# Moving the first projections of the decoder layers ahead of the barrier behind the attention part

## The chip, the cores and the metric

The kernel runs on the 8 cores of one Trainium2 chip, in two dies of four. Each core works on two sequences of its own and the cores exchange nothing. The time is device microseconds from the start to the end of the slowest core. Each core has five queues of instructions: TensorE (PE), VectorE (DVE), ScalarE (ACT), GpSimd (POOL) and SyncE (SP, which here only starts DMAs). They wait for each other by semaphores.

## The reference

Per sequence of 256 tokens with 128 channels:

```
x = x + attention(layernorm(x))                    # 16 heads of 8, banded mask
x = x + (self attention + cross attention)(layernorm(x), ctx)
h = layernorm(x)
for i in range(6):
    h = local_attention_layer(shift_tokens(h), Wqkv[i], q_scale[i], k_scale[i], Wo[i]) + h
    h = ffn_layer(shift_tokens(h), ln_g[i], ln_b[i], W1[i], b1[i], W2[i], b2[i]) + h
x = x + h

shift_tokens(t): channels 64 to 127 are taken from the token before
local_attention_layer: q, k, v = x @ Wqkv; q and k divided by their norm, times a scale per channel,
    rotated with position tables; windows of 32 tokens see themselves and the window before; softmax; @ Wo
```

Everything is float32. The projections to q and k are taken in three products of rounded parts.

## The kernel before

The program has three blocks, one behind the other, and a barrier of all five queues stands between two blocks: none goes on before all have come to its end.

**The attention part** (`attention_blocks`) computes both attentions of the two sequences in 40 units, two heads each, of which units 36 to 39 are the cross attention of sequence 1. Each queue has its own loop over the units. A unit on TensorE is: scores into one of two pairs of PSUM banks, the transposing of the exponentials of the unit before (`turn`), the subtraction of the row maximum (`shift`, cross units), and every second time the products with the values (`mix`). VectorE finds the maxima, ScalarE takes the exponentials and copies the transposed ones out. The slots in the two score banks are dealt out by the table `slots`, with other work placed behind a unit by `behind`: the bias sums of the FFN of layer 0 (`sum_bias`) behind unit 37. Behind unit 39 VectorE copies the last outputs and shifts the tokens of sequence 0 (`shift_tokens`) as the input of the layers. GpSimd prepares the weights and tables of layer 0 early on and has nothing else to do in this part.

**The layers** (`transformer_layers`) work on items, one layer of one sequence: 6 layers by 2 sequences, 12 items. For an item the q and k projections come in 8 pieces m = 0 to 7, k and q in turn, for a quad of four heads each. Piece m goes through all engines:

- TensorE: `project`, six matmuls of 256 columns (lines 1739 to 1741), into one of two buffers of `p_qk`
- ScalarE: `square` (line 1288); VectorE: `scale`, two products with the position tables (1510, 1511), which free the buffer
- GpSimd: `add_halves` (1164) and `rotate` (1174); TensorE: `sum_squares` (1783); ScalarE, once per two pieces: `invert_norms` (1298, 1300)
- VectorE: `lay` (1521), the rotated piece times the inverse norm; then DMAs bring it into pairs of heads, for k from SyncE (`pair_keys`), for q from ScalarE's queue (`pair_queries`, 1280)
- TensorE: `scores` for a quad (1820, 1828) once its pairs have landed; VectorE: the maximum (`highest`, 1532); and so on

The order on each queue is written out by hand: a **prologue** for item 0 and the beginning of item 1, and then a loop in which item it is attended, item it - 1 goes through its FFN and item it + 1 is projected. The prologue also ends the attention part for sequence 1 (`turn_last_outputs` 1749, `divide_last` 1558 to 1565, `turn_last_normed`, `project_last`, `add_last`, `norm_last` 1587, `turn_last_tokens`, `shift_last`), and copies transposed windows of the input (`turn_windows`, `copy_windows`). SyncE starts it with the load of the weights of layer 1 into `raw`, which ScalarE reads in `round_next_weights(1)` behind the second exponential of item 0.

**The end** (`add_and_store`) transposes, adds and stores.

## Time and profile before

| | us |
|---|---|
| median of 3 runs (lowest, highest) | 633.09 (630.89, 633.59) |
| the profiled execution | 634.36 |
| its span on the slowest core, core 6 | 632.5 |
| spans of the 8 cores | 623.5 to 632.5 |
| core 6: PE, DVE, ACT, POOL busy in its span | 584.2, 448.6, 372.4, 329.8 |

The span is the time from the first to the last instruction of a core. "Busy" counts instructions that compute; DMA issues, branches and waits are not in it. The clock is that which the chip granted TensorE, as a share of full speed. A name such as `f_pqk` is a tile: `a_` of the attention part, `f_` of the layers, `t_` shared.

### The profile page before, as it was taken

The page shows a single profiled execution, that of the slowest core. Times are in us where ns is not written, and L with a number is a line of the kernel's source. Part 1 is how long each engine was busy: PE and PEld are TensorE (multiplying, and loading weights), DVE is VectorE, ACT ScalarE, POOL GpSimd, SP SyncE. Part 2 cuts the span into 40 slices and gives each one's busy share as a digit, 9 for nine tenths or more (in the row PEclk, how much of TensorE's full clock was granted, in tenths as well). Part 3 has the DMA queues.
Part 4 walks back from the last instruction along what each step waited for, and adds up shares of the span by engine and source line. Part 5 has one row for each costly group of instructions (what it writes and reads, how often), then busy time and mean ns, then how long its engine had stood idle before and what let it go on. Part 6 is the DMA issues. An engine that isn't in the chain of part 4 may idle for free. (4 is left out here: it accounts for less than half of the span.)

```text
span 632.5 us, 14625 instructions; the slowest of 8 cores (623.5 to 632.5 us)
## 1 busy us (share of the span) xinstructions
PE 584.2 (92%) x5470; PEld 461.1 (73%) x5470; DVE 448.6 (71%) x904; ACT 372.4 (59%) x730; POOL 329.8 (52%) x314
## 2 busy tenths in 40 slices
PE   8998998978999998979989999899998999999875
PEld 6666675666778787867868788687887878778653
DVE  4577755739895786867869678686786868868622
ACT  3576766636663746637557574666847657475512
POOL 2360000009594772957937777287763977549300
PEclk9799999998899999979999999999999999999997
DMA  8300000015222045130261303513045230402200
GB/s 204 101 3 1 2 2 1 1 36 194 79 67 68 2 114 193 50 85 2 68 238 33 103 1 96 211 42 94 1 117 190 51 86 15 119 3 68 67 1 17
DMA packets 33061, 44.65 MB, mean 71 GB/s; under 512 B 5344, under 2 KB 31968, under 8 KB 32224
## 3 DMA queue, kind: packets, MB, share of 16 engines
q1 hardware_dynamic: 19168, 31.13, 17.4%
q10 hardware_dynamic: 13824, 12.59, 6.0%
q8 instruction: 44, 0.72, 0.5%
q14 instruction: 25, 0.20, 0.1%
HBM read 18.27 MB, written 0.26 MB: 29 GB/s over the span
## 5 line engine op out<-in xcount | busy, mean ns | idle before, releaser
L1164 POOL TENSOR_TENSOR f_sqs<-f_sq 128x256 f32<-128x256 f32 x96 | 78.5, 823 | 150.1 <-ACT f_sq L1288 148.8
L1174 POOL TENSOR_TENSOR f_rot<-f_up,f_vp 128x512 f32<-128x512 f32 x96 | 130.4, 1369 | 19.1 <-DVE f_laid_k L1521 18.7
L1884 PE MATMUL f_plast<-t_y_t,t_w_vo 128*128 128x256 f32 x384 | 90.4, 380 | 0.8 <-ACT t_y_t L1336 0.8
L1181 POOL TENSOR_TENSOR f_prob<-f_prob,f_rden 128x512 f32<-128x512 f32 x48 | 52.5, 1096 | 69.7 <-DVE f_rden L1543 69.7
L1510 DVE TENSOR_TENSOR f_up<-f_pqk,t_straight 128x512 f32<-128x512 f32 x96 | 65.6, 684 | 28.1 <-ACT f_sq L1288 15.3
L1884 PEld LDWEIGHTS f_plast<-t_y_t,t_w_vo 128*128 128x128 f32 x384 | 72.7, 190 | 11.2 <-ACT t_y_t L1336 1.4
L1288 ACT ACTIVATE f_sq<-f_pqk 128x512 f32<-128x512 f32 x96 | 57.1, 596 | 40.0 <-PE f_pqk L1741 36.3
L1739 PE MATMUL f_pqk<-f_xs_hi,t_wqk_hi 128*128 128x256 f32 x192 | 64.4, 336 | 1.1 <-DVE f_vp L1511 1.0
L1511 DVE TENSOR_TENSOR f_vp<-f_pqk,t_crossed 128x512 f32<-128x512 f32 x96 | 65.1, 678 | 0.0
L1783 PE MATMUL f_plast<-f_sqs,t_head_ones 128*128 128x256 f32 x192 | 58.3, 396 | 2.1 <-POOL f_sqs L1164 2.0
L1322 ACT ACTIVATE f_prob<-f_pscore 128x512 f32<-128x512 f32 x48 | 28.8, 599 | 48.0 <-PE f_pscore L1837 47.8
L1866 PE MATMUL f_pscore<-f_prob_t,t_xw 64*128 64x256 f32 x384 | 54.4, 401 | 2.7 <-DVE t_y_t L1550 2.7
L515 ACT ACTIVATE a_prob<-a_ps,a_negmax 128x128 f32<-128x128 f32 (+1 forms) x128 | 47.1, 427 | 16.3 <-DVE a_negmax L669 10.9
L1740 PE MATMUL f_pqk<-f_xs_lo,t_wqk_hi 128*128 128x256 f32 x192 | 54.6, 284 | 0.0
L1521 DVE SCALAR_TENSOR_TENSOR f_laid_k<-f_rn,f_rot 128x512 f32<-128x512 f32 x48 | 42.6, 888 | 16.8 <-ACT f_rn L1300 9.5
L1741 PE MATMUL f_pqk<-f_xs_hi,t_wqk_lo 128*128 128x256 f32 x192 | 54.5, 284 | 0.0
L1828 PE MATMUL f_pscore<-t_k_pairs,t_q_pairs 128*32 128x128 f32 x1536 | 52.1, 279 | 0.0
L1532 DVE TENSOR_REDUCE f_negmax<-f_pscore 128x8 fp32r<-128x512 f32 x48 | 33.1, 689 | 23.8 <-PE f_pscore L1828 23.4
L1866 PEld LDWEIGHTS f_pscore<-f_prob_t,t_xw 64*128 64x128 f32 x384 | 34.0, 186 | 16.1 <-issue 8.0
L1739 PEld LDWEIGHTS f_pqk<-f_xs_hi,t_wqk_hi 128*128 128x128 f32 x192 | 36.5, 190 | 11.7 <-DVE f_vp L1511 7.3
L1828 PEld LDWEIGHTS f_pscore<-t_k_pairs,t_q_pairs 128*32 128x32 f32 x1536 | 43.9, 114 | 0.8
L1538 DVE TENSOR_REDUCE f_den<-f_prob 128x8 f32<-128x512 f32 x48 | 32.5, 678 | 12.7 <-ACT f_prob L1322 12.5
(199 smaller groups left out, 1249.7 us busy)
## 6 DMA issues: line engine op xcount, KB each, us to landing
t_raw<-w_layers SPq DMA_DIRECT2D x6, 2632.0 KB, 11.1
t_k_pairs<-f_laid_k SPq DMA_DIRECT2D x192, 64.0 KB, 2.1
t_q_pairs<-f_laid_q ACTq DMA_DIRECT2D x96, 128.0 KB, 2.2
a_w<-w_attn SPq DMA_DIRECT2D x1, 576.0 KB, 5.1
t_trig<-consts SPq DMA_DIRECT2D x1, 512.0 KB, 6.4
a_x<-x SPq DMA_DIRECT2D x2, 128.0 KB, 3.2
out<-stream SPq DMA_DIRECT2D x1, 256.0 KB, 2.3
a_w<-w_attn SPq DMA_DIRECT2D x1, 196.0 KB, 4.2
```

The source lines that it names most:

```text
L1164: nc.gpsimd.tensor_tensor(out=sqs[:, m % 2], in0=sq[:, m % 2, 0], in1=sq[:, m % 2, 1], op=ALU.add)\
L1174: nc.gpsimd.tensor_tensor(out=rot[:, k % 3], in0=up[:, m % 2], in1=vp[:, m % 2, ::-1, :], op=ALU.add).then_inc(rotated, 1)
L1288: nc.scalar.activation(sq[:, m % 2].rearrange("p a n -> p (a n)"), p_qk[:, m % 2, :], ACT.Square)\
L1510: nc.vector.tensor_tensor(out=up[:, m % 2], in0=src, in1=straight[:, slot, t], op=ALU.mult)
L1511: nc.vector.tensor_tensor(out=vp[:, m % 2], in0=src, in1=crossed[:, slot, t], op=ALU.mult).then_inc(scaled, 1)
L1739: nc.tensor.matmul(out, hi, xs_hi[:], start=True, stop=False)
L1740: nc.tensor.matmul(out, hi, xs_lo[:], start=False, stop=False)
L1741: last = nc.tensor.matmul(out, lo, xs_hi[:], start=False, stop=True)
L1783: nc.tensor.matmul(p_norm[:, t * T:(t + 1) * T], head_ones[:], sqs[:, m % 2, :], start=True, stop=True)\
L1828: last = nc.tensor.matmul(p_score[32 * c:32 * c + 32, j % 2, to].rearrange("p (h k) -> p h k", h=2), q_pairs[:, j, pair, at:at + WINDOW], ...
L1866: last = nc.tensor.matmul(out.rearrange("p (j a n) -> p j a n", j=QUADS, a=2), xw[keys, it % 2, w if odd else w + 2, :], prob_t[keys, :, 2 ...
L1884: last = nc.tensor.matmul(p_att, w_vo[:, layer_of(it) % 2, head, :], y_t[:, head, :], start=(head == 0), stop=(head == HEADS - 1))
```

## The change

Three pieces of work for sequence 0, layer 0, go from the prologue into the last units of the attention part: the projections m = 0, 1, 2 on TensorE, the squares of 0 and 1 on ScalarE, the products with the tables of 0 and 1 on VectorE, and the sums of halves and rotations of 0 and 1 on GpSimd. With them go the rounding and splitting of the input (`round_first`, `split_first`). The token shift of sequence 0 moves from the end of VectorE's part to unit 37. The bias sums move from behind unit 37 to the very end, and with them VectorE's preparation of the FFN weights from unit 37 to behind unit 39. The prologue begins with the square of piece 2 and is written in a new order: the first scores stand ahead of the last tokens' transposing, which gets a place in `p_turn`.

To share buffers over the barrier, the PSUM banks become one set (`tiles.banks`), in which `p_score` and `p_qk` take a bank each of two pairs, and `sq`, `sqs`, `up`, `vp`, `rot`, `xs_hi` and `xs_lo` are laid over tiles of the attention part that are no longer read.

```diff
-              27: ("weights", 1), 29: ("cross", 1), 37: ("bias", 0)}
+              27: ("weights", 1), 29: ("cross", 1), 39: ("bias", 0)}
...
+            for m in range(2):
+                pool.wait_ge(t_layer.squared, m + 1)
+                add_square_halves(nc, t_layer, m)
+                pool.wait_ge(t_layer.scaled, m + 1)
+                rotate_projection(nc, t_layer, m)
...
             for u in range(UNITS):
+                if u == UNITS - 2:
+                    split_first()
...
+                if u == UNITS - 3:
+                    dve.wait_ge(h_set, 5)
+                    shift_tokens(nc, t_layer.xs[:, 0, FRONT:FRONT + T], t_layer.x[:, 0, :]).then_inc(t_layer.shifted_in, 1)
+                if u >= UNITS - 2:
+                    scale_first(u - UNITS + 2)
...
-            copy_out(UNITS - 1)
+            dve.wait_ge(t_layer.w_in, 16)
+            take_ffn_weights(nc, t_layer, 0)
             copy_outputs(3)
-            dve.wait_ge(h_set, 5)
-            shift_tokens(nc, t_layer.xs[:, 0, FRONT:FRONT + T], t_layer.x[:, 0, :]).then_inc(t_layer.shifted_in, 1)
+            take_ffn_bias(nc, dve, t_layer, 0, slot_of("bias", 0)[:, 0, :])
...
+            scores(UNITS - 1)
+            project_first(1)
+            turn(UNITS - 2)
+            shift(UNITS - 1)
+            mix(UNITS - 4)
+            turn(UNITS - 1)
+            pe.wait_ge(t_layer.scaled, 1)
+            project_first(2)
             mix(UNITS - 2)
+            free_slot("bias", 0)
+            sum_bias(nc, t_layer, slot_of("bias", 0)[:, 0, :])
```

**TensorE, the end of the attention part.** Before, from the scores of unit 38 on (`ps` the banks, `kc_tiles` the keys of the cross attention, `prob` exponentials, `negmax` maxima, `vc_a` values):

```order
L813 MATMUL a_ps<-a_kc_tiles,t_xw 128x256
L850 MATMUL a_ps<-t_ident,a_prob 128x128 [waits a_turned_v,a_turned_a,a_exped]
L850 MATMUL a_ps<-t_ident,a_prob 128x128 x3
L838 MATMUL a_ps<-a_negmax,t_ident_r 128x512 [waits a_maxed]
L813 MATMUL a_ps<-a_kc_tiles,t_xw 128x256 [waits a_context_set,a_queries_set,t_b1_set]
L813 MATMUL a_ps<-a_kc_tiles,t_xw 128x256
L884 MATMUL a_ps<-a_prob_t,a_vc_a 32x128 [waits a_turned_v,a_turned_a]
L884 MATMUL a_ps<-a_prob_t,a_vc_a 32x128 x15
```

Now:

```order
L908 MATMUL t_ps<-a_kc_tiles,t_xw 128x256
L269 MATMUL t_ps<-t_xs_hi,t_wqk_hi 128x256 [waits t_lo_split,t_lo_made,a_exped]
L270 MATMUL t_ps<-t_xs_lo,t_wqk_hi 128x256
L271 MATMUL t_ps<-t_xs_hi,t_wqk_lo 128x256
L269 MATMUL t_ps<-t_xs_hi,t_wqk_hi 128x256
L270 MATMUL t_ps<-t_xs_lo,t_wqk_hi 128x256
L271 MATMUL t_ps<-t_xs_hi,t_wqk_lo 128x256
L945 MATMUL t_ps<-t_ident,a_prob 128x128 [waits a_turned_v,a_turned_a,a_exped]
L945 MATMUL t_ps<-t_ident,a_prob 128x128 x3
L933 MATMUL t_ps<-a_negmax,t_ident_r 128x512 [waits a_maxed]
L908 MATMUL t_ps<-a_kc_tiles,t_xw 128x256 [waits a_context_set,a_queries_set,a_exped]
L908 MATMUL t_ps<-a_kc_tiles,t_xw 128x256
```

The six matmuls of the first projection stand between the scores of unit 38 and the transposing of unit 37; a second six follow the scores of unit 39, a third the transposing of unit 39.

**VectorE, from the last maximum to the first layings.** Before:

```order
L625 COPY t_y_t<-a_ps 128x512 [waits a_mixed]
L193 COPY t_xs<-t_x 64x256 [waits a_h_set]
L194 COPY t_xs<-t_x 64x255
L289 UNCONDITIONAL_BRANCH
L1489 UNCONDITIONAL_BRANCH [waits barrier_Pool_Activation_PE_DVE_SP_release]
L1492 MEMSET f_xs 64x1
L1493 MEMSET f_eps 128x1
L1498 TENSOR_TENSOR f_xs_lo<-t_xs,f_xs_hi 128x256 [waits f_hi_split,t_pads_set]
L1558 RECIPROCAL t_y_t<-f_pturn 128x64 [waits f_last_turned]
```

Now:

```order
L299 COPY t_vec<-t_raw 128x16 [waits t_w_in]
L300 COPY t_w<-t_raw 128x384
L301 TENSOR_SCALAR t_w<-t_raw 128x768
L704 COPY t_y_t<-t_ps 128x512 [waits a_mixed]
L309 TENSOR_TENSOR t_b<-t_ps,t_raw 128x6 [waits t_b1_sum]
L343 UNCONDITIONAL_BRANCH
L1583 UNCONDITIONAL_BRANCH [waits barrier_Pool_Activation_PE_DVE_SP_release]
L1586 MEMSET f_xs 64x1
L1587 MEMSET f_eps 128x1
L282 TENSOR_TENSOR t_v_attn<-t_ps,t_straight 128x512 [waits t_rotated,t_squared,t_pads_set]
L283 TENSOR_TENSOR t_v_attn<-t_ps,t_crossed 128x512
L1650 RECIPROCAL t_y_t<-t_ps 128x64 [waits f_last_turned]
```

The token shift and the split have left the places on both sides of the barrier; the FFN weights and the bias stand ahead of it, and behind it the products of piece 2 come ahead of the division.

**ScalarE, behind the barrier.** Now, from the first instruction of the layers on (`f_rn` inverse norms, `t_w_attn` squares, `t_xw` windows):

```order
L276 ACTIVATE t_w_attn<-t_ps 128x512 [waits t_halves_sum,t_projected,t_pads_set]
L1395 ACTIVATE f_rn<-t_ps 128x512 [waits f_summed]
L1397 ACTIVATE f_rn<-f_rn 128x512 [waits f_logged]
L276 ACTIVATE t_w_attn<-t_ps 128x512 [waits t_halves_sum,t_projected]
L1438 ACTIVATE t_y_t<-t_ps,t_y_t 128x256 [waits f_last_on_sum]
L1410 COPY t_xw<-t_ps 128x512 [waits f_xw_sum]
L276 ACTIVATE t_w_attn<-t_ps 128x512 [waits t_halves_sum,t_projected]
```

Before, the rounding and the squares of pieces 0 and 1 stood first and the first inversion behind the square of piece 2. Now it stands ahead of the square of piece 3, and that of piece 4 behind the copy of the first windows.

## Rows read from the trace of the kernel before

**Rows 1.** Spans and mean granted clock of the cores: the slowest.
```profile
core 6: 632.5 us, clock 0.970
```

**Rows 2.** Busy us (instructions) by stage, core 6: PE, PEld, DVE, ACT, POOL, clock, DMA.
```profile
138.50:164.50 26.00, 21.74 (x172) 17.64 (x172) 22.89 (x42) 12.64 (x25) 17.12 (x16) 0.74 0.53 170
164.50:195.50 31.00, 29.80 (x262) 23.74 (x254) 25.10 (x39) 19.71 (x34) 26.41 (x22) 1.00 0.24 65
195.50:632.50 437.00, 407.65 (x3897) 331.16 (x3896) 317.15 (x575) 256.11 (x449) 266.18 (x252) 0.98 0.26 76
```

**Rows 3.** Timeline, TensorE, end of attention part: start, us, operation, [idle before <-releaser].
```profile
127.10 1.40 PE L242 MATMUL a_ps<-t_raw 128*128 128x1 f32 x12
...
130.32 0.48 PE L838 MATMUL a_ps<-a_negmax,t_ident_r 128*128 128x512 f32 x1 [0.42 <-DVE a_negmax L699]
...
134.48 0.66 PE L850 MATMUL a_ps<-t_ident,a_prob 128*128 128x128 f32 x4 [1.00 <-ACT a_prob L546]
135.81 1.08 PE L884 MATMUL a_ps<-a_prob_t,a_vc_a 128*32 128x128 f32 x32 [0.68 <-ACT a_prob_t L508]
138.73 1.09 PE L1749 MATMUL f_pturn<-t_ident,t_y_t 128*128 128x128 f32 x8 [1.84 <-DVE f_eps L1493]
```

**Rows 4.** Timeline, VectorE, around the barrier.
```profile
136.96 0.69 DVE L625 COPY t_y_t<-a_ps 128x512 f32<-128x512 f32 x1 [4.50 <-PE a_ps L884]
137.57 0.28 DVE L193 COPY t_xs<-t_x 64x256 f32<-64x256 f32 x1
137.85 0.29 DVE L194 COPY t_xs<-t_x 64x255 f32<-64x255 f32 x1
138.50 0.06 DVE L1492 MEMSET f_xs<- 64x1 f32 x1 [0.35 <-PEq L289]
```

**Rows 5.** Groups by line, VectorE, 138.4 to 164.5: operation, count, busy us, mean ns.
```profile
L1510 DVE TENSOR_TENSOR f_up<-f_pqk,t_straight 128x512 f32<-128x512 f32 x8 | 5.5, 682 | 1.4 <-ACT f_sq L1288 1.2
...
L1521 DVE SCALAR_TENSOR_TENSOR f_laid_q<-f_rn,f_rot 128x512 f32<-128x512 f32 x4 | 3.3, 824 | 0.0
```

**Rows 6.** Timeline, VectorE, prologue.
```profile
139.22 0.43 DVE L1498 TENSOR_TENSOR f_xs_lo<-t_xs,f_xs_hi 128x256 fp32r<-128x256 f32 x1 [0.54 <-ACT f_xs_hi L1271]
...
141.76 0.69 DVE L1510 TENSOR_TENSOR f_up<-f_pqk,t_straight 128x512 f32<-128x512 f32 x1
...
142.97 0.69 DVE L1510 TENSOR_TENSOR f_up<-f_pqk,t_straight 128x512 f32<-128x512 f32 x1
...
145.50 0.69 DVE L1510 TENSOR_TENSOR f_up<-f_pqk,t_straight 128x512 f32<-128x512 f32 x1 [1.24 <-ACT f_sq L1288]
...
160.48 1.00 DVE L193 COPY t_xs<-t_x 64x256 f32<-64x256 f32 x1 [0.27 <-ACT t_x L1354]
...
162.42 0.68 DVE L1521 SCALAR_TENSOR_TENSOR f_laid_q<-f_rn,f_rot 128x512 f32<-128x512 f32 x1
```

**Rows 7.** Groups by line, GpSimd, 138.4 to 165: busy us, mean ns, idle before.
```profile
L1174 POOL TENSOR_TENSOR f_rot<-f_up,f_vp 128x512 f32<-128x512 f32 x8 | 11.7, 1469 | 1.9 <-DVE f_laid_k L1521 1.8 <-DVE f_vp L1511 0.2
L1164 POOL TENSOR_TENSOR f_sqs<-f_sq 128x256 f32<-128x256 f32 x8 | 5.8, 728 | 99.8 <-ACT f_sq L1288 99.8
```

**Rows 8.** Timeline, TensorE, prologue: a projection's start, its follower, the last scores.
```profile
147.03 0.36 PE L1739 MATMUL f_pqk<-f_xs_hi,t_wqk_hi 128*128 128x256 f32 x1
...
147.82 0.59 PE L1783 MATMUL f_plast<-f_sqs,t_head_ones 128*128 128x256 f32 x2
...
168.01 0.40 PE L1820 MATMUL f_pscore<-t_mask,t_ident_b 128*32 128x256 bf16 x8
```

**Rows 9.** DMA issues, 138 to 150: count, KB each, median us to landing.
```profile
t_raw<-w_layers SPq DMA_DIRECT2D x1, 2632.0 KB, 11.9
t_k_pairs<-f_laid_k SPq DMA_DIRECT2D x4, 64.0 KB, 2.4
t_q_pairs<-f_laid_q ACTq DMA_DIRECT2D x1, 128.0 KB, 2.1
```

**Rows 10.** Timeline, ScalarE's queue: the last issues of the prologue.
```profile
163.14 1.67 ACTq L1280 DMA_DIRECT2D t_q_pairs<-f_laid_q  x2
```

More of the change, by code:

```diff
@@ L1163, in add_halves @@
                     pool.wait_ge(summed, k - 1)
-                nc.gpsimd.tensor_tensor(out=sqs[:, m % 2], in0=sq[:, m % 2, 0], in1=sq[:, m % 2, 1], op=ALU.add)\
-                    .then_inc(halves_sum, 1)
+                add_square_halves(nc, tiles, m)
             def rotate(n, m):
@@ L1173, in rotate @@
                     pool.wait_ge(laid, k - 2)
-                nc.gpsimd.tensor_tensor(out=rot[:, k % 3], in0=up[:, m % 2], in1=vp[:, m % 2, ::-1, :],
-                                        op=ALU.add).then_inc(rotated, 1)
+                rotate_projection(nc, tiles, k)
             def normalise(it, u):
@@ L1734, in project @@
                     pe.wait_ge(scaled, k - 1)
-                for ab in range(2):
-                    at_w = ((t * QUADS + j) * 2 + ab) * P
-                    hi, lo = wqk_hi[:, slot, at_w:at_w + P], wqk_lo[:, slot, at_w:at_w + P]
-                    out = p_qk[:, m % 2, ab * T:(ab + 1) * T]
-                    nc.tensor.matmul(out, hi, xs_hi[:], start=True, stop=False)
-                    nc.tensor.matmul(out, hi, xs_lo[:], start=False, stop=False)
-                    last = nc.tensor.matmul(out, lo, xs_hi[:], start=False, stop=True)
-                last.then_inc(projected, 1)
+                multiply_inputs(nc, tiles, slot, m)
             def turn_last_outputs():
@@ L1931, in _ @@
             scores(0, 3)
+            pe.wait_ge(last_x_set, 1)
             turn_probs(0, 0)
```

257 lines of the change are left out of this document (149 added, 108 removed).

## Prediction

> **What bounds the kernel now.** I read the spans of the cores first [rows 1]. Core 6 ends last, at 632.5 us. Its profiled execution took 634.36 us, so 1.86 us lie outside the span, and the median of the runs, 633.1, is 1.3 us under it. I forecast a difference in microseconds on this execution and take it from the median.
>
> Then I read busy time by stage [rows 2]. The edit lives at the end of the attention part (up to 138.5) and in the prologue of the layers (138.5 to 164.5). Behind them the order of work is that of before. TensorE is 29.8 of 31.0 us busy from 164.5 to 195.5 and 93% busy in the 437 us after, so that part can neither absorb nor add much: if it starts earlier, it ends earlier by as much. The prologue looks different. TensorE's granted clock is 0.74 of full there, ScalarE is busy 12.6 us (its DMA issues not counted), GpSimd 17.1, and VectorE 22.9 of 26.0 us. VectorE sets the prologue's length, and the gain has to be read from its row, not from TensorE's.
>
> **1. The end of the attention part.** TensorE's last units are short of work [rows 3]: behind the bias sums of 127.10 it waits 0.42 us for a maximum, 1.00 us for an exponential and 0.68 us for a copy, 2.1 us together. Its last product ends at 136.89. Only then does VectorE copy the outputs and shift the tokens (136.96 to 138.14), and the first work behind the barrier shows at 138.50 [rows 4]. TensorE starts the layers at 138.73.
>
> The change puts three projections there. One is six matmuls; the one that starts at 147.03 has its follower at 147.82 [rows 8], 0.79 us, so three cost 2.4 us. The bias sums (1.4 us) only move from behind unit 37 to the very end. So 2.4 us go against 2.1 us of gaps. The two squares on ScalarE, the four rotated products on VectorE (2.4 us) and the two sums and two rotations on GpSimd (2 x (0.73 + 1.47) = 4.4 us [rows 7]) meet engines that are idle here: VectorE waited 4.50 us before its last copy [rows 4], and GpSimd had 99.8 us without work in front of its first sum [rows 7]. TensorE would end at 136.9 + 0.3 = 137.2. What VectorE still does behind that is the addition of the bias, about 0.2 us, in place of 1.18 us. The exit moves from 138.14 to 137.4. **Term: -0.7 us.** Bounds: if 1.0 us of the gaps stays, since exponentials now queue behind squares on ScalarE, +0.3. If units 38 and 39 gain on top, because the bias sums no longer stand ahead of them, -1.3.
>
> Here a rule is weighed. The row: in the prologue, with GpSimd at work, the first copy of the token shift takes 1.00 us [rows 6]. The same copy took 0.28 us at 137.57, with GpSimd idle [rows 4]. The Trainium skill (SBUF — State Buffer, section Who interferes with whom) says that VectorE and GpSimd share a pair of ports, which copies, scalings and operations with two SBUF inputs on VectorE can hold, one engine blocking the other for a whole instruction. The trace agrees, by 0.72 us on that copy. The rule speaks against this change: the three operations on FFN weights, which ran on VectorE with GpSimd idle, now come right behind the second products, just as GpSimd starts its second rotation. By the rule they wait up to one rotation, 1.5 us, and end near 135.9; by the row of the undisturbed copy, near 134.4. The outputs can be copied only at about 135.7, so the sum is the same by either within 0.2 us.
>
> **2. VectorE's work in the prologue.** Gone are two pairs of products out of eight [rows 5] and the split of the inputs. Two first products stand 1.21 us apart (141.76 and 142.97), and the split takes 0.43 us [rows 6]. 2 x 1.21 + 0.43 = 2.85, all of it on the engine that bounds. **Term: -2.85 us.** It can be less only if VectorE waits where it worked, which is the next term. The maximum of the first scores now stands ahead of the last layings instead of behind them; that costs nothing in itself.
>
> **3. VectorE's gaps in the prologue.** Of 3.1 us idle before [rows 2], 0.54 us stood at the entry, 1.24 us before the third products, waiting for a square, and 0.27 us before the last tokens' shift [rows 6]. Now the entry waits for the square of projection 2, 0.6 us: as before. The 1.24 us go, since projection 2 is already computed at the entry. The 0.27 us go, since a maximum stands ahead of that shift. About 0.5 us comes back before the products of projection 4: its square now stands on ScalarE behind the copy of the first windows, and that behind TensorE's turning of the last sequence's outputs, which waits for VectorE's own division. **Term: -1.0 us**, bounds +0.5 (the pairing below makes a new gap) and -2.2 (most gaps close).
>
> Stretched operations I leave as they are: four layings of queries take 3.3 us where the undisturbed ones take 0.68 each [rows 5, 6], and that copy loses 0.7 us. The same operations meet the same GpSimd work. Either way by 1.2 us; it is in the range.
>
> **4. What is late next.** The scores need the pairs. Those of the queries are issued by ScalarE, the last at 163.14 in 1.67 us [rows 10], and land 2.1 us later [rows 9]. Placing ScalarE's new order row by row, I get the first pair at 147 and the last issued by 160.2, landed by 162.4. The last scores of the first item started at 168.01 [rows 8] and would now at 163.4. Slack 1.0 us. The load of the next layer's weights occupies the DMA from 138.6 on for 11.9 us [rows 9]. The first keys' pairs would now be issued at about 142.5, in the middle of it, no longer at its end. Were they held until it lands, the first scores could start near 152 instead of 150.4. VectorE's next laying and the first maximum come behind that, so this costs 0 to 0.8 us. I take 0, since the four issued near 147.5, with the load still under way, landed in 2.4 us, 0.3 more than the queries' [rows 9].
>
> The first scores also no longer wait for the last sequence's tokens; that gains nothing of its own, since VectorE bounds. The rounding of the inputs and two squares leave ScalarE in the prologue, two sums and two rotations leave GpSimd; neither bounds, so nothing is counted. Views on shared tiles issue no instruction.
>
> **Sum:** 0.7 + 2.85 + 1.0 = 4.55, rounded 4.6 us. 634.4 - 4.6 = 629.8 for the profiled execution, **628.5 us** against the median.
>
> **The rivals.**
> *A, larger gain.* Stretched operations become fewer and gaps close: 1.3 + 2.85 + 2.2 + 0.8 = 7.1 us, 626.0. For it: a gap-free VectorE has just 19.6 us of work left from an entry 1 us earlier. Against: GpSimd's rotations take 1469 ns each [rows 7], so they are disturbed in turn and have to be somewhere.
> *B, ScalarE becomes the bound.* Squares, inversions and windows sum to about 12 us after the entry, and 8 issues of 0.6 us hold what is queued behind them. If its own waits grow by 2.4 us beyond my placing, the last pairs land at 164.8, the last scores start at 165.8 and the gain is 2.2 us: 630.9. Against: it is half idle today.
> *C, slower.* The clock of 0.74 over 26 us is 13.5 us at the half level, 1.2 GHz [rows 2], and costs nothing while VectorE bounds. If the moved work shifts that low stretch behind the prologue, onto a TensorE that is 96% busy, it costs 13.5 / 2 = 6.8 us against 4.6: 635.3. It decides from 9.2 us of overlap. For it: TensorE stays thinly loaded in the prologue, six matmuls poorer. Against: the stretch from 164.5 on was at 1.00.
> *D, the moved work does not shorten the prologue*, because something fixed in time ends it. The candidate is the next layer's weights. They landed at 150.5, and the layers use them only behind the first exponentials, after 165; 160 would still do. Only the entry's 0.7 us would be left: 632.4.
>
> **How the numbers follow.** 0.5%, 3.2 us, is about what a measurement of this kernel can tell from no change. Chances: forecast 0.56 (its own range 627.0 to 630.0), A 0.15, B 0.16, C 0.08, D 0.05. Faster by over 0.5% is nearly all of the forecast (0.54), A, and the near side of B (0.06): 0.75. Slower by over 0.5% is C with a longer low stretch than I priced, 0.05; C as priced and the rest are within 0.5%, 0.20. The range leaves out C, D and the far end of A, and takes in the 2.7 us by which the runs of before differ: 625.3 to 631.4.
>
> **What would show it.** Entry: TensorE turns the last sequence's outputs at about 138.0, with the bias sums as its last work before. Prologue: six pairs of products on VectorE instead of eight, VectorE still over 85% busy, no gap of over 1 us before the third laying; the last queries' pairs issued near 160, the last scores near 163.4. Behind: from those scores to the end the same length within 1 us. A gap of 2 us or more on VectorE in front of a laying or a maximum would speak for B, a clock under 1 in the 31 us after the prologue for C. The prediction is wrong if the gain is not complete at those scores, or if VectorE is not the busiest engine between.

## The result: 0.9% slower, and where the prologue's gain went

The changed kernel took 640.17 us (median of 20 runs), the kernel before 634.74 us (median of 20 on the same chip). The ratio is 1.0087, 95% interval 1.0063 to 1.0111: slower by 5.5 us, where 4.6 us of gain were predicted. Ratios use only executions in which no die is over 1% longer than the other at a lower clock and which lie within 1.5% of their kernel's fastest; the medians are over all executions.

The spans of the cores in the profiled execution of the changed kernel (640.17 us), the slowest and the three fastest:

```profile
core 2: 638.4 us, clock 0.967
...
core 5: 625.2 us, clock 0.981
core 6: 624.8 us, clock 0.981
core 7: 624.7 us, clock 0.985
```

**The attention part and the prologue gained nearly what was predicted.** Core 6 is the one whose rows stand ahead of the prediction. Its timeline after, TensorE (start, us, operation):

```profile
137.54 1.09 PE L1832 MATMUL t_ps<-t_ident,t_y_t 128*128 128x128 f32 x8 [0.79 <-DVE f_eps L1587]
...
164.07 0.40 PE L1904 MATMUL t_ps<-t_mask,t_ident_b 128*32 128x256 bf16 x8
```

The layers start 1.2 us earlier (138.73 in [rows 3]), and the last scores of item 0 start at 164.07 instead of 168.01 [rows 8], 3.9 us earlier (predicted: 163.4). That is 1.2 us from the exit and 2.75 us from the prologue. VectorE's timeline, the same core:

```profile
136.79 0.16 DVE L309 TENSOR_TENSOR t_b<-t_ps,t_raw 128x6 f32<-128x6 f32 x1 [0.71 <-PE t_ps L258]
...
138.21 0.69 DVE L282 TENSOR_TENSOR t_v_attn<-t_ps,t_straight 128x512 f32<-128x512 f32 x1 [0.72 <-DVE f_eps L1587]
...
155.47 0.75 DVE L209 COPY t_xs<-t_x 64x256 f32<-64x256 f32 x1
...
157.17 0.68 DVE L1613 SCALAR_TENSOR_TENSOR f_laid_q<-f_rn,t_attn_in 128x512 f32<-128x512 f32 x1
```

The last laying comes at 157.17 instead of 162.42 [rows 6], 5.25 us earlier. Behind the entry, where VectorE waits 0.72 us for a square, there are no gaps in front of the products or of the token shift any more. But the last scores follow 6.9 us behind that laying, where it was 5.6 us: from 157.2 to 164.0 TensorE's granted clock is 0.50, and the projections that now stand there run at the lower level.

**The loop gave it back, and more.** Busy time by stage, the columns of [rows 2]: core 6, then core 2. The last stretch begins on each core where item 0 adds its residual (195.5 in [rows 2]):

```profile
core 6 of [0, 1, 2, 3, 4, 5, 6, 7], span 624.8 us
...
137.30:160.30 23.00, 16.18 (x166) 13.35 (x170) 21.32 (x40) 11.87 (x24) 13.82 (x12) 0.93 0.63 203
160.30:191.50 31.20, 30.02 (x247) 23.89 (x246) 23.70 (x36) 18.86 (x33) 26.41 (x22) 0.94 0.21 57
191.50:624.80 433.30, 406.13 (x3897) 329.71 (x3896) 314.90 (x575) 256.32 (x449) 266.09 (x252) 0.99 0.26 77
```

```profile
190.00:638.40 448.40, 413.45 (x3896) 334.54 (x3888) 321.30 (x575) 256.18 (x449) 266.56 (x252) 0.97 0.25 74
```

The same 3896 or 3897 matmuls take 437.0 us before on core 6 [rows 2], 433.3 us now on core 6 and 448.4 us on core 2. So the part that was to be the same length is 15 us longer on one core than on another of the same execution. A steady measure is the time from the addition of the residual in item 0 (VectorE, line 1653 before, 1742 after) to that in item 10. Averaged over eight cores it was 386.9 us before (384.7 to 390.9) and 395.0 us after (386.7 to 400.9). I call it *the ten items* below.

**Where core 2 lost it.** VectorE at the end of item 4, whose turn it is to prepare the next layer's weights:

```profile
348.32 0.68 DVE L1613 SCALAR_TENSOR_TENSOR f_laid_q<-f_rn,t_attn_in 128x512 f32<-128x512 f32 x1
352.25 2.68 DVE L1613 SCALAR_TENSOR_TENSOR f_laid_k<-f_rn,t_attn_in 128x512 f32<-128x512 f32 x1 [3.24 <-DMA t_q_pairs<-f_laid_q]
354.85 2.82 DVE L1613 SCALAR_TENSOR_TENSOR f_laid_q<-f_rn,t_attn_in 128x512 f32<-128x512 f32 x1
357.59 0.41 DVE L1742 TENSOR_TENSOR f_xs<-t_ps,t_x 64x256 f32<-64x256 f32 x1
```

GpSimd, ScalarE's queue and TensorE at the same place:

```profile
352.02 5.10 POOL L221 TENSOR_TENSOR t_wqk_lo<-t_raw,t_wqk_hi 128x1024 fp32r<-128x1024 f32 x2 [1.88 <-ACT t_wqk_hi L215]
```

```profile
347.06 1.19 ACTq L1378 DMA_DIRECT2D t_q_pairs<-f_laid_q  x2
...
350.06 1.88 ACT L215 CAST t_wqk_hi<-t_raw 128x2048 fp32r<-128x2048 f32 x1
```

```profile
358.58 1.19 PE L2063 MATMUL t_ps<-f_xs,t_mean_w 128*128 128x256 f32 x2 [5.14 <-DVE f_xs L1743]
```

And the kernel before, core 6, at the same item: VectorE, GpSimd and TensorE.

```profile
354.78 0.69 DVE L1521 SCALAR_TENSOR_TENSOR f_laid_k<-f_rn,f_rot 128x512 f32<-128x512 f32 x1 [1.24 <-ACT f_rn L1300]
355.39 0.68 DVE L1521 SCALAR_TENSOR_TENSOR f_laid_q<-f_rn,f_rot 128x512 f32<-128x512 f32 x1
```

```profile
356.56 4.70 POOL L205 TENSOR_TENSOR t_wqk_lo<-t_raw,t_wqk_hi 128x1024 fp32r<-128x1024 f32 x2 [1.89 <-ACT t_wqk_hi L199]
```

```profile
357.35 0.70 PE L1981 MATMUL f_pqk<-f_xs,t_mean_w 128*128 128x256 f32 x2
```

A chain of four links can be read from this:

1. The last two layings reuse buffers of the second pair of quads, so they wait until its transfer (the queries, issued from ScalarE at 347.06) has landed. Here it lands at about 352.2; before, on core 6, the layings waited for the inverse norms, not for it (on four of the eight cores for the transfer, but by at most 0.34 us more).
2. By then GpSimd has begun to split the next layer's weights (352.02, two halves in 5.10 us). While it runs, a laying takes 2.68 and 2.82 us instead of 0.68. The Trainium skill (SBUF — State Buffer, section Who interferes with whom) says that an operation of VectorE with two SBUF inputs contends with a GpSimd instruction that reads SBUF. The trace agrees: the laying and the split both have two.
3. TensorE needs what VectorE does next and stands for 5.14 us (about 3 us where one laying alone is long).
4. From the end of that wait on its granted clock is at the lower level, 1.2 GHz. The columns are those of [rows 2], core 2, four windows of 4 us:

```profile
355.00:359.00 4.00, 0.42 (x1) 0.45 (x2) 3.96 (x4) 0.00 (x0) 2.12 (x1) 0.72 0.30 68
359.00:363.00 4.00, 4.00 (x24) 2.55 (x27) 2.49 (x6) 0.93 (x3) 1.04 (x1) 0.50 0.19 64
363.00:367.00 4.00, 4.00 (x88) 3.16 (x80) 1.91 (x4) 3.38 (x7) 0.86 (x1) 0.93 0.02 4
367.00:371.00 4.00, 3.42 (x17) 2.68 (x17) 2.38 (x5) 2.49 (x5) 4.00 (x6) 1.00 0.00 0
```

I call it *the collision* below. In the profiled executions it happened in item 2 on three of eight cores before and on five after; in item 4 on none before and on six after. Core 6 before, the slowest, in item 2: VectorE and TensorE.

```profile
274.19 2.84 DVE L1521 SCALAR_TENSOR_TENSOR f_laid_q<-f_rn,f_rot 128x512 f32<-128x512 f32 x1
```

```profile
277.94 1.19 PE L1981 MATMUL f_pqk<-f_xs,t_mean_w 128*128 128x256 f32 x2 [3.17 <-DVE f_xs L1654]
```

Core 2 after had both: from item 1's residual to item 5's the four steps took 41.6, 42.4, 44.1 and 42.5 us, where undisturbed ones take 38.2, 38.6, 38.2 and 39.0 us.

**Why the transfer lands late** is in the DMA record of the window 348.6 to 350.4 on core 2:

```profile
q10 hardware_dynamic: 171, 0.14, 24.0%
q1 hardware_dynamic: 70, 0.06, 13.9%
q8 instruction: 1, 0.02, 6.9%
q14 instruction: 1, 0.01, 4.3%
```

Queue 8 brings instructions: 44 packets of 16 KB in the whole program, the same number before and after. One of them starts at 348.99 and takes 2.0 us, while the queries are on their way. TensorE's queue holds 11,342 instructions before and 11,346 after (matmuls, weight loads, semaphore instructions), so 44 packets are one for each 256 of TensorE's. The Trainium skill (Runtime: NRT & Kernel Launch, section Instruction fetch mechanics) says that an engine refills its instruction memory in blocks of 16 KB, 256 instructions, over a DMA queue of its own, and that this is mostly hidden. The count here agrees; what follows shows that it isn't hidden here: the cost falls on the transfer that the packet meets.

The medians over eight cores, worked out from the traces, of the packet's start relative to ScalarE's cast of the next weights, and of the second queries' time from issue to landing:

| | item 2: packet, landing | item 4: packet, landing |
|---|---|---|
| before | -2.0 us, 3.5 us | -0.4 us, 2.2 us |
| after | -2.0 us, 3.7 us | -1.1 us, 4.0 us |

Queue 14 brings instructions as well, in packets of 8 KB, and in item 4 its packet moved with the change too, from 1.4 us ahead of the cast to 0.7 us (medians). The runs below clear it: with that packet at -1.4 us the second queries land in 2.2 us before but in 3.7 us in experiment 3, with it at -0.7 us in 4.0 us after but in 2.1 us in experiment 6, and within each pair only the packet of queue 8 moved.

So the four semaphore instructions that the change adds to TensorE ahead of the loop (the waits of `project_first`) were a suspect: they shift every later packet by four instructions of the program. That is a theory until it is tried.

### The profile page after: what moved, and what is told of

Its sections match the earlier page's. It is cut to its first block and busy times, and to the rows that moved or that the text cites. A ratio compares the mean times of both kernels' runs of the same rounds, so it can differ in the third digit from the quotient of the medians.

```text
span 638.4 us, 14628 instructions; the slowest of 8 cores (624.7 to 638.4 us)
## 1 busy us (share of the span) xinstructions
PE 584.7 (92%) x5470; PEld 461.2 (72%) x5470; DVE 453.8 (71%) x904; ACT 372.1 (58%) x730; POOL 331.0 (52%) x314
## 5 line engine op out<-in xcount | busy, mean ns | idle before, releaser
L287 POOL TENSOR_TENSOR t_w_attn<-t_w_attn 128x256 f32<-128x256 f32 x96 | 79.2, 829 | 143.7 <-ACT t_w_attn L276 137.7
L292 POOL TENSOR_TENSOR t_attn_in<-t_v_attn 128x512 f32<-128x512 f32 x96 | 130.6, 1370 | 21.9 <-DVE f_laid_k L1613 17.0
L1968 PE MATMUL t_ps<-t_y_t,t_w_vo 128*128 128x256 f32 x384 | 93.1, 388 | 0.8 <-ACT t_y_t L1433 0.8
L282 DVE TENSOR_TENSOR t_v_attn<-t_ps,t_straight 128x512 f32<-128x512 f32 x96 | 65.7, 684 | 29.6 <-ACT t_w_attn L276 17.4
L1968 PEld LDWEIGHTS t_ps<-t_y_t,t_w_vo 128*128 128x128 f32 x384 | 74.6, 195 | 12.3 <-ACT t_y_t L1433 1.7
L276 ACT ACTIVATE t_w_attn<-t_ps 128x512 f32<-128x512 f32 x96 | 57.1, 596 | 38.7 <-PE t_ps L271 35.7
L269 PE MATMUL t_ps<-t_xs_hi,t_wqk_hi 128*128 128x256 f32 x192 | 64.8, 338 | 1.6 <-issue 1.0
L283 DVE TENSOR_TENSOR t_v_attn<-t_ps,t_crossed 128x512 f32<-128x512 f32 x96 | 65.1, 678 | 0.0
L1950 PE MATMUL t_ps<-f_prob_t,t_xw 64*128 64x256 f32 x384 | 56.7, 414 | 2.7 <-DVE t_y_t L1642 2.7
L1867 PE MATMUL t_ps<-t_w_attn,t_head_ones 128*128 128x256 f32 x192 | 56.8, 386 | 0.0
```

The costliest lines, as they stand in the source:

```text
L269: nc.tensor.matmul(out, hi, t.xs_hi, start=True, stop=False)
L276: nc.scalar.activation(t.sq[:, m % 2].rearrange("p a n -> p (a n)"), t.banks[m % 2][:, 1, :], ACT.Square)\
L282: nc.vector.tensor_tensor(out=t.up[:, m % 2], in0=src, in1=t.straight[:, slot, m % 2], op=ALU.mult)
L283: nc.vector.tensor_tensor(out=t.vp[:, m % 2], in0=src, in1=t.crossed[:, slot, m % 2], op=ALU.mult).then_inc(t.scaled, 1)
L287: nc.gpsimd.tensor_tensor(out=t.sqs[:, m % 2], in0=t.sq[:, m % 2, 0], in1=t.sq[:, m % 2, 1], op=ALU.add)\
L292: nc.gpsimd.tensor_tensor(out=t.rot[:, k % 3], in0=t.up[:, k % 2], in1=t.vp[:, k % 2, ::-1, :], op=ALU.add)\
```

## The experiments

Each was timed against the kernel before on the same chip. "Mean span" is the mean over all cores of all runs that the ratio uses; it is steadier than the slowest core. Counts of collisions and the ten items come from one profiled execution each; that of the changed kernel with fewer waits took 643.26 us, 1.5% over its median, so its counts are weak. One idle product in float32 counts as four instructions of TensorE's queue (two weight loads, two matmuls), so the expectations' "14 fewer" are 56 there. Of waits written in a row, two come out as one instruction here (eight more in experiment 3 are four, 28 in experiment 11 are 14).

| run | TensorE's instructions | ratio (95%) | mean span | collisions, item 2 / 4, of 8 cores | ten items |
|---|---|---|---|---|---|
| before | 11,342 | 1 | 626.8 to 628.0 | 3 / 0 | 386.9 |
| after | 11,346 | 1.0087 (1.0063 to 1.0111) | 631.2 | 5 / 6 | 395.0 |
| after, split late | 11,346 | 0.9966 (0.9924 to 1.0007) | 625.3 | 0 / 0 | 388.9 |
| before, split late | 11,342 | 0.9973 (0.9934 to 1.0013) | 625.9 | 0 / 0 | 386.0 |
| before, 4 waits more | 11,346 | 1.0094 (1.0057 to 1.0131) | 633.5 | 1 / 7 | 392.9 |
| after, waits fewer | 11,343 | 0.9947 (0.9908 to 0.9986) | 624.8 | 1 / 1 | 388.9 |
| after, waits fewer, split late | 11,343 | 0.9915 (0.9884 to 0.9946) | 623.5 | 0 / 0 | 386.6 |
| after, fetch 14 later | 11,290 | 0.9872 (0.9842 to 0.9902) | 621.1 | 0 / 0 | 384.6 |
| the same, split late | 11,290 | 0.9873 (0.9845 to 0.9901) | 621.1 | 0 / 0 | 384.5 |
| before, fetch 10 later | 11,302 | 1.0066 (1.0041 to 1.0091) | 631.0 | 3 / 0 | 389.8 |
| before, fetch 15 later | 11,282 | 0.9939 (0.9907 to 0.9971) | 625.3 | 0 / 0 | 384.6 |
| after, wide warming, length restored in part | 11,304 | 1.0043 (1.0012 to 1.0075) | 629.4 | 2 / 0 | 389.4 |
| after, fetch 14 later, rotations back | 11,290 | 0.9887 (0.9839 to 0.9936) | 623.3 | 0 / 0 | 385.7 |
| **after, pairing early** | 11,346 | **0.9856 (0.9827 to 0.9884)** | 620.6 | 0 / 0 | 384.7 |
| before, pairing early | 11,342 | 0.9907 (0.9880 to 0.9933) | 624.5 | 0 / 0 | 384.3 |
| after, fetch 14 later, pairing early | 11,290 | 0.9856 (0.9829 to 0.9884) | 620.9 | 0 / 0 | 384.6 |

**1 and 2. The collision itself.** GpSimd's split may begin only behind the last laying, in both kernels:

```diff
                 if prepares(it):
+                    pool.wait_ge(laid, PROJ * (n + 1))
                     for half in range(2):
                         split_next_weights(layer_of(it) + 1, half)
```

> The changed kernel with one more wait: GpSimd starts the split of the next layer's first weights only behind VectorE's last laying of the item, at both items that prepare weights. Theory (collision: the split overlaps the last laying, which then takes 2.84 us instead of 0.68, TensorE waits about 3 us for it and runs at half clock for some us behind): no laying over 1 us is left in the loop, no wait of 3 us at the mean product, and the prologue's gain of 4 to 9 us shows in the span: ratio to before 0.985 to 0.992, about 626 to 629.5 us. Rival 1 (the collision is not what costs, the loop is slower all along by the new places of the tiles): ratio stays at 1.005 to 1.010. Rival 2 (the late split makes the next layer's weights late): no long laying, but a wait for them at the head of the next layer, ratio above 1.00.

> The kernel before with the same added wait of GpSimd. Theory: three of its eight cores, the slowest among them, meet the collision once, at the first of the two items; without it the slowest core loses one wait of 3.2 us and the half clock behind it: ratio 0.990 to 0.996, about 629 to 632 us. It is also what the first experiment is to be compared with: their difference is what the change brings when no collision is in the way, 3 to 5 us. Rival (the collision costs nothing, or the late split costs as much): 0.998 to 1.004.

Measured: no laying over 0.69 us among the last ones; the mean span of the changed kernel falls from 631.2 to 625.3 us, of the kernel before by about 1 us. So the collision accounts for 5.9 of the 10.1 us between the changed kernel and its undisturbed version of experiment 6. But both ratios missed: 0.9966 where 0.985 to 0.992 was expected, and 0.9973 where 0.990 to 0.996 was; the second can't be told from no effect. The ten items are still 388.9 us. In item 4 the queries still land 4.1 us after their issue (median), and the last layings wait for them, collision or not.

**3 and 4. Four instructions of TensorE.** Added to the kernel before at the very start, where TensorE idles (eight waits more in the source, four instructions more in the queue):

```diff
-            pe.wait_ge(ones_made, 1)
+            for _ in range(9):
+                pe.wait_ge(ones_made, 1)
```

and taken from the changed kernel:

```diff
             def project_first(m):
-                pe.wait_ge(exped, 2 * (UNITS - 4))
-                pe.wait_ge(t_layer.lo_made, 2)
-                pe.wait_ge(t_layer.lo_split, 1)
+                if m == 0:
+                    pe.wait_ge(exped, 2 * (UNITS - 4))
+                    pe.wait_ge(t_layer.lo_made, 2)
+                    pe.wait_ge(t_layer.lo_split, 1)
```

> The kernel before with four more semaphore instructions at the start of TensorE's program, on a semaphore that is long set, and nothing else. In the changed kernel the same number was added ahead of the layers. Theory (TensorE's fetch of its instructions, a 16 KB packet every 256 instructions or so, shares the DMA engines with the paired queries; four instructions more put the fetch of the second weight-preparing item into the way of the pairing, which then lands at 3.6 us or more instead of 2.6 or less, and the laying loses the race with the split): long layings of 2.8 us appear at the second item, on four cores or more, and the time goes up by one collision, 4 to 7 us: ratio 1.006 to 1.012, about 638.5 to 642. Rival (the place of the fetch is not the cause; the new prologue's order or the tiles' places are): no long laying at the second item, ratio 0.998 to 1.002.

> The changed kernel with its three waits ahead of the early scores written for the first of the two products alone, so that TensorE's program has the four semaphore instructions less and is as long as before's. Theory (as in the run with four more): the second item's collision goes, the first item's stays as the kernel before has it, on some cores: ratio 0.991 to 0.998, about 629 to 633.5 us. Rival (place of the fetch not the cause): long layings at the second item on four cores or more as in the changed kernel, ratio 1.005 to 1.010.

This is the experiment that decides. The kernel before, with four instructions more that do nothing, is as slow as the changed kernel: 1.0094, collisions in item 4 on seven cores instead of none, the packet at -1.1 us and the landing at 3.7 us (medians), as in the changed kernel. And the changed kernel, three instructions shorter (the expectation took them for four), is at 0.9947. One window of 2 us of DMA, core 7 of the lengthened kernel, has the same packet among the queries, which now take 3.1 us:

```profile
q8 instruction: 1, 0.02, 3.2%
q14 instruction: 1, 0.01, 1.0%
issues: line engine op xcount, KB each, median us to landing
t_q_pairs<-f_laid_q ACTq DMA_DIRECT2D x2, 128.0 KB, 3.1
```

**5. Both edits in the changed kernel.**

> The changed kernel with both edits: three of its waits written for the first early projection alone, and GpSimd's split behind the last laying. In the earlier runs each edit alone gave a mean core span of 625.3 and 624.8 us, against 631.2 of the changed kernel and 626.8 of before. Theory: no long laying on any core, the second item's pairing lands in about 2.1 us again, mean core span 623.5 to 624.5, the slowest core 627 to 628.5 us, ratio 0.988 to 0.993. Rival (the two edits remove the same loss, nothing is left for the second): as the better of the two, ratio 0.995.

0.9915, mean span 623.5 us: as the theory has it. The rival (nothing left for the second edit) expected 0.995.

**6 to 8. The packet moved out of the way.** TensorE starts with 20 idle products that warm it. Written wider, they are fewer instructions for the same columns, and every packet falls later in the program:

```diff
-            for n in range(WARM):
-                nc.tensor.matmul(p_out[:, 0, 0:P], ones, ones, start=True, stop=True)
+            for blocks in (4, 4, 4, 4, 2, 2):
+                nc.tensor.matmul(p_out[:, 0, 0:blocks * P].rearrange("p (t n) -> p t n", n=P), ones,
+                                 ones.unsqueeze(1).broadcast_to([P, blocks, P]), start=True, stop=True)
```

> The changed kernel with 14 fewer instructions at the start of TensorE: the 20 idle products that warm it are written as 6 wider ones of the same columns. All later fetches of instructions fall 14 instructions later in the program. Theory (place of the fetch): at both weight-preparing items the fetch falls behind the pairing's transfer, the queries' pairs land in 2.1 to 2.6 us, no laying is long, with no other edit: mean core span 623.5 to 625.5, ratio 0.988 to 0.995. Rival (the place is not it): as the changed kernel, 1.005 to 1.010. If the fetch falls on another transfer that counts, a wait of 1 to 2 us shows there instead.

> The same with GpSimd's split behind the last laying as well. Theory: nothing is left to collide, so the same as without it within 0.3%, ratio 0.988 to 0.994. If it is faster than the run before by over 0.5%, collisions still happened there.

> The kernel before with 10 fewer instructions at the start of TensorE (20 idle products as 10 of twice the columns), which puts its fetches at the same place of the program as in the changed kernel with 14 fewer. Theory: the collision at the first weight-preparing item, which three of eight cores had, goes: mean core span 625.5 to 626.3 against 626.8, ratio 0.993 to 0.998; and what is between this run and the changed kernel's twin is the change alone, with the fetch out of the way: 2 to 4.6 us. Rival (place is not it): 1.000.

With 14 products fewer the changed kernel takes 626.31 us (median), 0.9872: the packet now starts at the cast in item 2 and 2.4 us behind it in item 4, the queries land in 2.14 us, and the ten items take 384.6 us. The late split adds nothing to that, as expected. Its layings, core 6 (min/median/max ns, then the waits in front of them), beside core 2 of the changed kernel:

```profile
L1614 DVE SCALAR_TENSOR_TENSOR f_laid_q<-f_rn,t_attn_in x40: 673/678/686, 218.5 to 575.3; 128x512 f32<-128x512 f32 x40
...
  ACT f_rn L1398: 9.9, 9
  DMA t_q_pairs<-f_laid_q: 1.3, 1
```

```profile
L1613 DVE SCALAR_TENSOR_TENSOR f_laid_q<-f_rn,t_attn_in x40: 672/679/2845, 216.8 to 590.2; 128x512 f32<-128x512 f32 x40
...
  DMA t_q_pairs<-f_laid_q: 9.3, 4
```

The kernel before with 10 fewer (the 20 products as 10 of 256 columns) missed its expectation: 1.0066, where 0.993 to 0.998 was expected. The expectation had counted products: ten fewer are 40 instructions and 14 fewer are 56, so the fetches were not at the place that they have in the changed kernel of experiment 6. Two things had gone otherwise. The packet of item 2 stood at -1.4 us, not behind the cast, and three cores had the collision as before. And a packet now fell on the same transfer in item 1, which prepares no weights: core 1 waits there for the landing,

```profile
235.38 0.69 DVE L1522 SCALAR_TENSOR_TENSOR f_laid_k<-f_rn,f_rot 128x512 f32<-128x512 f32 x1 [2.23 <-DMA t_q_pairs<-f_laid_q]
```

and from item 0's residual to item 1's it took 40.7 us instead of 39.5 (all eight cores: 40.4 to 42.6). So a late landing cost 1.2 us on this core with no split near it. The miss taught that an item that prepares no weights can be hit too.

**9 and 11. The twin, and a control.**

```diff
+            for blocks in (4, 4, 4, 4, 4):
```

in place of (4, 4, 4, 4, 2, 2) and in the kernel before; and the changed kernel with its six wide products and 28 more waits on a semaphore that is long set, which are 14 instructions.

> The kernel before with 15 fewer instructions at the start of TensorE (5 idle products of 512 columns for 20 of 128). With 10 fewer the fetch at the first weight-preparing item stood at 1.3 to 1.5 us ahead of the cast, still in the way of the pairing. Theory: with 5 more it comes within about 0.6 us ahead of the cast or behind it, the queries' pairs land in under 2.7 us at both items, and no core has a long laying: mean core span 625 to 626, ratio 0.990 to 0.997. It is then the twin of the changed kernel with 14 fewer (621.1), and the difference of 4 to 5 us is the change alone. Rival (the changed kernel gains only because its fetches are lucky): 621 to 622.5 here too, ratio 0.983 to 0.987. Third case: a new collision elsewhere, as with 10 fewer, over 628.

> Control for the experiment with 14 fewer instructions: the same 6 wide idle products, and 14 semaphore instructions on a semaphore that is long set in place of the 14 products saved, so that TensorE's program is as long as in the changed kernel. Theory (only the count of instructions matters): the long layings of the changed kernel are back, mean core span 630 to 633, ratio 1.005 to 1.010. Rival (the form of the warming products brought the gain, by the clock at the start): as with 14 fewer, 0.985 to 0.989.

The twin is undisturbed, 0.9939, mean span 625.3 us, ten items 384.6 us: the same as those of the changed kernel with the packets out of the way. So that kernel was not lucky beyond being undisturbed, and **the change alone is worth 625.3 - 621.1 = 4.2 us.** (The two ran on different chips, on which the kernel before had mean spans of 627.9 and 628.0 us.)

The control restored fewer instructions than I meant, since a product counts four and each of the 14 restored instructions one: 11,304. It was at 1.0043, just under the expected 1.005 to 1.010, and far from 0.9872: the form of the products is not what helps. By accident it is the best evidence for the count: at 11,302 the kernel before and at 11,304 the changed one have the packets at -1.4 and -1.3 us in item 2 and at +2.0 and +1.9 us in item 4, the same collisions in item 2 only (3 and 2 cores), and the same new wait in item 1.

**12. The rotations back.** The changed kernel with 14 fewer products, and GpSimd's rotations of pieces 0 and 1 at the head of the prologue:

```diff
                 add_square_halves(nc, t_layer, m)
-                pool.wait_ge(t_layer.scaled, m + 1)
-                rotate_projection(nc, t_layer, m)
...
+            rotate(0, 0)
+            rotate(0, 1)
             add_halves(0, 2)
```

> The changed kernel with 14 fewer instructions, and the two rotations of pieces 0 and 1 on GpSimd back at the head of the prologue instead of ahead of the barrier. Theory of the prediction (GpSimd does not bound the prologue, its moved work counts nothing): no difference beyond 0.5 us to the 621.1 us mean core span, ratio 0.986 to 0.989. Rival (the first layings and the products of piece 2, which need the buffers of piece 0, wait for these rotations; two of 1.4 us each): the start of the first scores 1.5 to 3 us later, mean core span 622.5 to 624, ratio 0.990 to 0.993.

The ratio, 0.9887 (0.9839 to 0.9936), does not tell the two apart. The mean span, 623.3 against 621.1 us, is on the rival's side, and so is VectorE's timeline (core 3), which now waits for the buffer of piece 0 at its first products:

```profile
134.04 0.69 DVE L282 TENSOR_TENSOR t_v_attn<-t_ps,t_straight 128x512 f32<-128x512 f32 x1 [1.19 <-POOL t_attn_in L292]
...
144.20 0.69 DVE L282 TENSOR_TENSOR t_v_attn<-t_ps,t_straight 128x512 f32<-128x512 f32 x1 [0.98 <-ACT t_w_attn L276]
```

Without the rotations in the way, that first wait is 0.72 us (core 1 of experiment 6). The traces settle it: from VectorE's first instruction behind the barrier to item 0's residual it takes 55.9 us with the rotations back (eight cores: 55.3 to 57.3) and 53.9 us with them moved (53.3 to 54.7), and the last laying comes at 21.6 instead of 19.9 us. So GpSimd's moved work is worth about 2 us, in one profile of each.

**10, 13 and 14. The path, without touching the packets.** So far only the place of the packets was varied, or the split. Whether it is this one transfer that counts, shows when it is issued some 3 us earlier and everything on TensorE stays:

```diff
                     square(n, 6)
+                    pair_queries(n, 1)
                     copy_windows(n, 2)
                     square(n, 7)
                     invert_norms(n, 2)
-                    pair_queries(n, 1)
                     invert_norms(n, 3)
```

> The changed kernel with one move on ScalarE's queue in the loop: the transfers of the second pair of queries are issued behind the square of piece 6 instead of behind the fourth inversion of norms, some 3 us earlier; TensorE's program and so the place of its fetches are as in the changed kernel. Theory (what costs is that the fetch makes this transfer land at 3.6 us or more, behind the moment at which the last two layings could start): issued 3 us earlier it may be just as late in landing and nobody waits; no long laying, layings of piece 6 wait for the norms and not for the transfer: mean core span 621 to 623, ratio 0.986 to 0.990. Rival 1 (the fetch does harm in another way, as its place alone was varied so far): still 628 to 631, ratio 1.00 to 1.01. Rival 2 (the issue now holds up what is behind it on ScalarE, the copy of the windows): each item some 0.5 us longer, 5 us in all, ratio 0.995 to 1.000.

> The kernel before with the same move. Theory: as with its fetches 15 instructions later (625.3 us mean core span, ratio 0.994): 625 to 626, ratio 0.992 to 0.996, no long laying; the difference to the changed kernel with this move is again 3.5 to 4.6 us, the change alone. Rival: as before, 0.998 to 1.002.

> The changed kernel with both, the fetches 14 instructions later and the early issue. Theory: both take away the same loss, so nothing on top: 621 us mean core span, ratio 0.986 to 0.989. Rival (each takes away a part): under 620, ratio below 0.985.

All three are as the theory expects, the mean span of the first 0.4 us under its range (620.6, expected 621 to 623). The packets are where they were (-2.0 and -1.2 us, medians), and nobody waits: the changed kernel takes 626.53 us (median), ratio 0.9856; 0.9907 for the kernel before; and moving the packets as well adds nothing (0.9856). Core 0 of the changed kernel with the early issue, item 4: ScalarE's queue, VectorE, GpSimd.

```profile
336.00 1.20 ACTq L1378 DMA_DIRECT2D t_q_pairs<-f_laid_q  x2
```

```profile
342.65 0.69 DVE L1613 SCALAR_TENSOR_TENSOR f_laid_k<-f_rn,t_attn_in 128x512 f32<-128x512 f32 x1 [1.24 <-POOL t_attn_in L292]
343.26 0.68 DVE L1613 SCALAR_TENSOR_TENSOR f_laid_q<-f_rn,t_attn_in 128x512 f32<-128x512 f32 x1
```

```profile
344.44 4.69 POOL L221 TENSOR_TENSOR t_wqk_lo<-t_raw,t_wqk_hi 128x1024 fp32r<-128x1024 f32 x2 [1.89 <-ACT t_wqk_hi L215]
```

The issue is at 336.00, 6.5 us ahead of the cast (342.47) where it was 3.0 us ahead, and the layings end ahead of the split again, without a wait that orders them. This version beats both kernels, the kernel before by 1.4%. The change's own worth comes out a second time: 624.5 - 620.6 = 3.9 us.

## Why the prediction was wrong, by its steps

- **The step that failed** stands ahead of the numbered terms: from 164.5 on "that part can neither absorb nor add much: if it starts earlier, it ends earlier by as much". TensorE was 93% busy there and its order was that of before, and both were true. But the stretch held a race that the average hides: the last laying against GpSimd's split, won in item 4 on eight cores (on core 6 by 0.5 us, 355.39 + 0.68 against 356.56) and already lost in item 2 on three, the slowest among them. The loss stood in the trace of before, in item 2 of core 6, as a laying of 2.84 us and a wait of 3.17 us on TensorE. I did not read the loop by item or by core and so took 437.0 us for a constant, where undisturbed items would have made it less. The change added four instructions to TensorE's queue ahead of the loop and so shifted its instruction packets; item 4 lost the race too. The ten items went from 386.9 to 395.0 us.
- **The exit**, -0.7 us: 1.2 us on core 6, within its bounds (+0.3 to -1.3), and 1.3 us between the twins of experiments 9 and 6 on the cores without a stretch of low clock ahead of it. The bias sums were TensorE's last work before the barrier, as predicted.
- **VectorE's removed work and its gaps**, -2.85 and -1.0 us: VectorE's last laying came 5.25 us earlier, of which 1.2 are the exit; 4.05 us against 3.85. Between the twins (means of eight cores) it comes 3.85 us earlier past the barrier, the very sum. But "nothing is counted" for GpSimd was wrong, below, so the agreement is in part luck.
- **The last scores** at 163.4: 164.07 on core 6. The gain at the laying was not all of it there: 2.75 of 4.05 us on core 6, 3.1 of 3.85 us between the twins. The undisturbed twins differ by 4.2 and 3.9 us in their mean spans, against a sum of 4.6. So the sum holds within 0.7 us, with more from the exit and less from the prologue than forecast.
- **GpSimd's moved work, "nothing is counted"**: mis-sized. With the rotations back in the prologue VectorE waits 1.19 us at its first products, item 0's residual comes 2.0 us later past the barrier, and the mean span was 2.2 us longer. Without it the last laying comes only 2.1 us earlier past the barrier than in the undisturbed kernel before (21.6 against 23.7), so VectorE's two terms, 3.85 us, were together too large by 1.8 us. Which of the two, stays open.
- **Rival C**, slower by a stretch of low clock behind the prologue, was the right sign by the wrong mechanism. There was such a stretch on core 6 (clock 0.94 over the 31.2 us from 160.3, where [rows 2] had 1.00). That is 2 x 0.06 x 31.2 = 3.7 us at the half level and costs half of it, 1.9 us. Its beginning, from 157.2 on, is probably what the last scores lost on core 6. It did not turn the sign: the undisturbed changed kernels have such stretches too and are 3.9 to 4.2 us faster than their twins. It was the loop's waits that brought most of the low clock that costs: 9.8 us per core between 180 and 560 us against 2.1 before (means of eight cores), mostly a consequence of the collisions and late landings, since in the twins of experiments 6 and 9 it was 0.
- The rule that was weighed, of the port pair that VectorE and GpSimd share, showed at the place looked at: the scaling of the FFN weights takes 1.65 us on every core where it took 0.61. It ended at 134.96 on core 6, ahead of the outputs' copy at 135.39, and cost nothing, as the sum had it. What was missed is a stage that the change doesn't touch, where the same meeting was worth 2.2 us a laying.

The range (625.3 to 631.4) took in the runs of the change without the collision (626.3 and 626.5 us), though these are also rid of what the kernel before loses in its own collisions (634.7 against 631.65 us undisturbed). It did not take in the change as it is: its chance for slower, 0.05, stood on rival C alone, and no rival had a wait in the loop as its mechanism.

## What to carry to other kernels

A stage whose code is unchanged is not unchanged in time: before calling it constant, compare its repeats by item and by core, and look for an operation that sometimes takes four times its usual time, since there stands a race that any edit upstream can win or lose. Instructions count even where they cost no time of their own; if a kernel's time jumps with a harmless edit, pad TensorE's queue by a few instructions at an idle place and measure again, before the edit is judged. And the remedy is to give the transfer slack (issue it as soon as its source is ready), not to look for a lucky count: one line moved on ScalarE's queue made both kernels faster, by 0.9% and, with the change, 1.4%.

## What the runs showed of the hardware

- A fetch of TensorE's instructions, one 16 KB packet in 0.9 to 2.0 us, made a transfer of 128 KB, with which it met, land after 3.0 to 4.5 us instead of 2.1. Whether it does so hangs on tenths of a microsecond: at -0.5 us from the cast the queries mostly landed in 2.1 to 2.6 us, at -0.9 to -2.0 us in 3.0 to 4.5 us, and between these two either happened. By which resource the packet holds up the others was not tried.
- While GpSimd subtracts 128 x 1024 elements with two inputs in SBUF, a laying of 128 x 512 on VectorE takes 2.68 to 2.88 us instead of 0.68. It starts just behind a half of the split and ends just behind its end (core 2: 352.25 to 354.92, the half 352.02 to 354.37; the next 354.85 to 357.67, the half 354.33 to 357.12), 0.55 us behind it both times, so it looks held for the whole of it.
- In ten of the eleven collisions of the changed kernel a stretch of 3.4 to 6.8 us at 1.2 GHz began around the end of TensorE's wait of 3 to 5 us, so a collision costs more than its wait. In the changed kernel 631.2 - 625.3 = 5.9 us per core went with the long layings alone; at 11 collisions on 8 cores, as in the one profile, that is an estimated 4.3 us each, where the wait of a single one is 3 us.
- The cores of one execution differ by more than the change is worth: 624.7 to 638.4 us after, 613.6 to 622.8 us in the undisturbed kernel of the sixth experiment. Part of it is the clock in the first 110 us, at the half level for 0 to 10.2 us: the barrier behind the attention part is reached at 132.5 to 132.8 us on the cores of experiment 6 without such a stretch and at 136.7 to 137.0 us on those with 10.2 us of it.
